# Thin chain in the row-sum bank, its copies on ScalarE, and a written-out order for the last tiles

### Which function is being tuned?

```python
# x: (2, 512, 512), ctx: (2, 1024, 512); D = 512, 16 heads of 32, HID = 2048
def xattn(xn, ctx):                         # xn = layernorm(x)
    img, txt = ctx[:, :257], ctx[:, 257:]
    q  = rms(xn @ q_w + q_b) * norm_q       # k, k_img likewise; v, v_img plain
    out = softmax(q k^T / sqrt(32)) v + softmax(q k_img^T / sqrt(32)) v_img
    return out @ o_w + o_b

def ffn(y):                                 # y = layernorm(x2)
    t = layernorm(y)[:, -1, :] @ agg_w + agg_b       # one row for each batch
    for _ in range(4):                               # the "thin chain"
        h = gelu((layernorm(t) * pn_gamma + pn_beta) @ d1_w + d1_b)
        t = t + (h @ d2_w + d2_b)
    bc = (t @ bc_w + bc_b)[:, None, :]
    gate = sigmoid(y @ gate_w + gate_b)
    return layernorm(y + gate * bc) * out_gamma + out_beta

x2 = x + xattn(layernorm(x), ctx)
result = x2 + ffn(layernorm(x2))
```

### What was edited?

The thin chain gets one unit for each of its four steps. Its product with d1 and the transposes ahead of it use the row-sum bank 6 while the unit does not; TensorE's first sum in that unit waits until VectorE has read the product (`gelu_in`). The row `t` stays in PSUM where it is summed, and VectorE takes statistics and normalizes from there. ScalarE copies `t`, the transposed hidden rows and the product with d2, which VectorE did before. Each product of the chain is issued in one piece, not in two halves. The gate tiles lie at fixed steps, five before the end of attention, and the events behind the last unit are written out in order. There, tiles 6 and 7 get their statistics and normalization one by one on VectorE, tile 7's mix moves from GpSimd to VectorE, and the last stage of every tile has two VectorE operations where it had three.

```diff
+MIX_DVE = (7,)
+F_AT = (110, 114, 117, 120, 124)
-CHUNKS = 2
+O_AT = ((34, 35), (67, 66), (101, 102))
...
     for k in range(K_STEPS):
-        at(s, 'ch_ln', 2 + k)
-        at(s + 1, 'ch_turn', 1 + k)
-        s = closed(s + 2)
+        s = 8 * (9 + k)
+        if k == 0:
+            summed(s + 1, 'ch_agg', 0)
+        behind(s + 2, 'ch_ln', 2 + k)
+        at(s + 3, 'ch_copy', 2 + k)
+        at(s + 4, 'ch_turn', 1 + k)
         for kc in range(KC):
-            at(s + kc // CHUNKS, 'ch_d1', k, kc)
-        s += KC // CHUNKS
-        at(s, 'ch_gelu', k)
-        at(s + 1, 'ch_hT', k)
-        s = closed(s + 2)
+            at(s + 5, 'ch_d1', k, kc)
+        at(s + 6, 'ch_gelu', k)
+        at(s + 7, 'ch_hT', k)
         for m in range(KC):
-            at(s + m // CHUNKS, 'ch_d2', k, m)
-        s += KC // CHUNKS
-        at(s, 'ch_sum', k)
+            at(s + 8, 'ch_d2', k, m)
         if k < K_STEPS - 1:
-            at(s, 'ch_stat', 3 + k)
-        s += 1
+            summed(s + 9, 'ch_sum', k)
...
+    plan += [('f_norm', 5), ('f_stat2', 3), ('weigh', NU - 1), ('f_gate', 4, 0), ('f_gate', 4, 1), ('f_exp', 4), ('f_sig', 4), ('f_out', 3),
+             ('o', 3, 0), ('f_turn', 5), ('x_stat', 6), ('f_stat2', 4), ('x_norm', 6),
+             ('o', 3, 1), ('x_stat', 7), ('x_norm', 7), ('f_out', 4),
+             ('f_gate', 5, 0), ('f_gate', 5, 1), ('f_turn', 6), ('f_turn', 7), ('f_exp', 5), ('f_sig', 5), ('f_mix', 5), ('f_stat2', 5),
+             ('f_gate', 6, 0), ('f_gate', 6, 1), ('f_exp', 6), ('f_out', 5), ('f_sig', 6),
+             ('f_gate', 7, 0), ('f_gate', 7, 1), ('f_exp', 7), ('f_mix', 6), ('f_stat2', 6), ('f_sig', 7), ('f_mix', 7),
+             ('f_stat2', 7), ('f_out', 6), ('f_out', 7)]
...
 JOBS = {...
-        'ch_turn': 'dve', 'ch_agg': 'dve', 'ch_d1': 'dve', 'ch_hT': 'dve', 'ch_d2': 'dve', 'ch_sum': 'dve',
+        'ch_turn': 'dve', 'ch_agg': 'act', 'ch_d1': 'dve', 'ch_hT': 'act', 'ch_d2': 'act', 'ch_sum': 'act',
...
+    for n, e in enumerate(jobs):
+        if e[0] == 'ch_d1' or e[0] == 'ch_turn' and 1 <= e[1] <= K_STEPS:
+            bank_of[n] = SUM_BANK
...  TensorE, PV
                 if c == N_ADDED:
                     if u > 0:
                         pe.wait_ge(attn_done, u)
+                    if 9 <= u < 9 + K_STEPS:
+                        pe.wait_ge(gelu_in, u - 8)
...  ScalarE
+            def ch_copy(i):
+                act.wait_ge(ch_summed, K_STEPS) if i == 2 + K_STEPS else act.wait_ge(ch_norm, i + 1)
+                act.copy(th[:, :], psum[0:32, bank_of[raw_row_job(i)], :]).then_inc(emptied_by['act'], 1)
+            def ch_hT(k):
+                job = job_at[('ch_hT', k)]
+                act.wait_ge(job_done, job + 1)
+                act.copy(hT[:].rearrange("p k n -> p (k n)"), psum[:, bank_of[job], :]).then_inc(emptied_by['act'], 1)
+            def ch_d2(k, j):
+                if j < KC - 1:
+                    return
+                job = job_at[('ch_d2', k, KC - 1)]
+                act.wait_ge(job_done, job + 1)
+                act.copy(hb[:, :], psum[:, bank_of[job], :]).then_inc(emptied_by['act'], 1)
+            def x_stat(f):
+                act.wait_ge(x2_stats, f + 1)
+                rstd(xterms[:, 0, f:f + 1], mv[:, f, 1:2], epsln[:, 0:1]).then_inc(x2_rstd, 1)
...  VectorE
-                dve.tensor_tensor(th[:, :], psum[0:32, bank_of[job], :], th[:, :], ALU.add).then_inc(emptied_by['dve'], 1)
+                dve.tensor_tensor(raw_row(3 + k), raw_row(3 + k), th[:, :], ALU.add).then_inc(ch_summed, 1)
+                dve.wait_ge(ch_summed, k + 1)
...
-                dve.tensor_tensor(z, psum[:, bank_of[job], :], rows[:, R_GATE, :], ALU.add).then_inc(emptied_by['dve'], 1)
-                dve.wait_ge(emptied_by['dve'], emptied(job)[1])
-                dve.tensor_scalar(z, z, -41.0, None, ALU.max).then_inc(z_ready, 1)
+                gate = psum[:, bank_of[job], :]
+                link(dve.tensor_tensor(gate, gate, rows[:, R_GATE, :], ALU.add))
+                dve.tensor_scalar(z, gate, -41.0, None, ALU.max).then_inc(emptied_by['dve'], 1)
+            def x_norm(f):
+                dve.wait_ge(x2_rstd, f - XS + 2)
+                dve.wait_ge(mix_done, f - NX + 1)
+                dve.tensor_scalar(x2n[:, f % NX, :], residual(f), mv[:, f, 0:1], xterms[:, 0, f:f + 1], ALU.subtract, ALU.mult)\
+                   .then_inc(x2n_last, 1)
+            def f_mix(f):
+                h, b, _ = unit(NG * (f // 2))
+                z = zt[:, f % NX, :]
+                dve.wait_ge(gate_done, f + 1)
+                dve.wait_ge(*x2n_of(f))
+                link(dve.tensor_tensor(z, z, (bcb0, bcb1)[b][:, :], ALU.mult))
+                link(dve.tensor_tensor(z, z, x2n[:, f % NX, :], ALU.add))
...  f_out
+                dve.wait_ge(f_stats, f + 1)
+                link(dve.scalar_tensor_tensor(z, z, fmv[:, f % 2, 0:1], rows[:, R_OG, :], ALU.subtract, ALU.mult))
                 dve.wait_ge(f_rstd, f + 1)
                 dve.wait_ge(x2b_ready, f + 1)
-                link(dve.tensor_scalar(z, z, fmv[:, f % 2, 0:1], frs[:, f % 2:f % 2 + 1], ALU.subtract, ALU.mult))
-                link(dve.tensor_tensor(z, z, rows[:, R_OG, :], ALU.mult))
-                dve.tensor_tensor(residual(f), z, residual(f), ALU.add).then_inc(out_ready, 1)
+                dve.scalar_tensor_tensor(residual(f), z, frs[:, f % 2:f % 2 + 1], residual(f), ALU.mult, ALU.add).then_inc(out_ready, 1)
```

More of the change, by code:

```diff
@@ L50 @@
 XS = 6
-F_EVERY = 3
-F_TAIL = 3
+MIX_DVE = (7,)
+F_AT = (110, 114, 117, 120, 124)
 LEAD = 4
@@ L189, in at, with behind @@
             post.setdefault(step, []).append(('ch_rstd', e[1]))
-    def closed(s):
-        while any((s + n + ahead) % 8 == 1 for n in range(1, KC // CHUNKS)):
-            s += 1
[L195 to L206, removed]
-    for k in range(K_STEPS):
-        at(s, 'ch_ln', 2 + k)
-        at(s + 1, 'ch_turn', 1 + k)
-        s = closed(s + 2)
-        for kc in range(KC):
-            at(s + kc // CHUNKS, 'ch_d1', k, kc)
-        s += KC // CHUNKS
-        at(s, 'ch_gelu', k)
-        at(s + 1, 'ch_hT', k)
-        s = closed(s + 2)
+    def behind(step, *e):
+        post.setdefault(step, []).append(e)
@@ new lines, in summed @@
+    def summed(step, *e):
+        behind(step, *e)
+        behind(step, 'ch_stat', e[1] + 3 if e[0] == 'ch_sum' else 2)
+        at(step + 1, 'ch_rstd', e[1] + 3 if e[0] == 'ch_sum' else 2)
+    at(67, 'ch_row')
+    at(69, 'ch_stat', 0)
+    at(70, 'ch_ln', 0)
+    at(70, 'ch_stat', 1)
+    at(71, 'ch_ln', 1)
+    at(72, 'ch_turn', 0)
+    for k in range(K_STEPS):
+        s = 8 * (9 + k)
[4 more added lines that the diff above has]
+        at(s + 4, 'ch_turn', 1 + k)
+        for kc in range(KC):
+            at(s + 5, 'ch_d1', k, kc)
+        at(s + 6, 'ch_gelu', k)
+        at(s + 7, 'ch_hT', k)
@@ L217, in make_plan @@
         for m in range(KC):
-            at(s + m // CHUNKS, 'ch_d2', k, m)
-        s += KC // CHUNKS
-        at(s, 'ch_sum', k)
+            at(s + 8, 'ch_d2', k, m)
         if k < K_STEPS - 1:
-            at(s, 'ch_stat', 3 + k)
[L223 to L228, removed]
-    at(s, 'res2')
[L231 to L239, removed]
-                     (5, ('f_exp', f)), (6, ('f_sig', f)), (8, ('f_stat2', f)), (9, ('f_out', f))):
-            older = extra.setdefault(s + n, [])
-            older.insert(1 if e == ('f_gate', f, 1) and older[:1] == [('f_gate', f, 0)] else 0, e)
-        s += F_EVERY if s < 8 * NU else F_TAIL
@@ L245, in make_plan @@
[L245 to L248, removed]
-        for n in range(2):
[L250 to L255, removed]
+            summed(s + 9, 'ch_sum', k)
+        else:
+            behind(s + 9, 'ch_sum', k)
+            behind(s + 9, 'ch_copy', 3 + k)
@@ new lines, in make_plan @@
+    s = 8 * (9 + K_STEPS) + 2
+    behind(s, 'ch_turn', 1 + K_STEPS)
+    behind(s + 1, 'ch_bc')
+    s += 4
+    at(s, 'ch_spread', 0)
+    at(s + 1, 'ch_spread', 1)
+    at(s, 'res2')
+    at(s, 'f_terms')
+    for f in range(5):
+        s = F_AT[f]
+        for n, e in ((1, ('f_norm', f)), (2, ('f_turn', f)), (3, ('f_gate', f, 0)), (4, ('f_gate', f, 1)),
+                     (5, ('f_exp', f)), (6, ('f_sig', f)), (8, ('f_stat2', f)), (9, ('f_out', f))):
+            if s + n < 8 * NU - 1:
+                older = extra.setdefault(s + n, [])
+                older.insert(1 if e == ('f_gate', f, 1) and older[:1] == [('f_gate', f, 0)] else 0, e)
@@ L256, in make_plan @@
+    for k in range(3):
+        for n in range(2):
+            if (k, n) == (2, 0):
+                behind(O_AT[k][n], 'o', k, n)
+            else:
+                extra.setdefault(O_AT[k][n], []).insert(0, ('o', k, n))
+    assert max(extra) < 8 * NU
+    for r in range(8 * NU + 2):
         if r < 8 * NU:
@@ L267, in make_plan @@
                 add('attn', r // 8 - 1)
-        if r % 8 == 1 and 8 < r <= 8 * NU + 1:
-            add('weigh', r // 8 - 1)
         t = r + ahead
@@ L280, in make_plan @@
             plan.append(e)
```

(94 more changed lines are left out.)

4 lines of the change are left out of this document (2 added, 2 removed).

### What does the profiler show before the change?

The page is one execution under the profiler, slowest core; times in us unless marked ns, Lnnn a source line. Parts: engine busy times, 40 slices in busy tenths (PEclk is TensorE's granted clock), DMA queues, the critical chain, the costliest instruction groups (busy, mean ns, idle before and its releaser), DMA issues.

```text
span 587.7 us, 9896 instructions
## 1 busy us (share of the span) xinstructions
PE 528.0 (90%) x3800; PEld 322.5 (55%) x3800; DVE 377.0 (64%) x773; ACT 305.3 (52%) x543; POOL 238.4 (41%) x142
## 2 busy tenths in 40 slices
PE   4999999697998999999999978898999989999860
PEld 3888878475754555465655544354445445554330
DVE  3488577397665666666675794466655737257766
ACT  4963467141464566266664642546543454685441
POOL 1320133020167355636663360334233526387343
PEclk9999999799998999999999988799999989799976
DMA  8975489547989687576776744242515413200001
GB/s 304 401 245 199 164 203 261 176 160 279 229 259 249 182 212 206 117 202 182 205 185 170 202 113 125 56 99 78 131 43 150 99 37 113 72 1 36 20 36 54
DMA packets 61327, 91.92 MB, mean 156 GB/s; under 512 B 4512, under 2 KB 29104, under 8 KB 60704
## 3 DMA queue, kind: packets, MB, share of 16 engines
q1 hardware_dynamic: 56848, 74.68, 45.5%
q0 software_dynamic: 3312, 14.51, 7.5%
q10 hardware_dynamic: 1120, 2.10, 1.1%
HBM read 71.87 MB, written 19.66 MB: 156 GB/s over the span
## 4 chain that ended last, share of the span: by engine, by line
PE 67%; DVE 13%; DMA 10%; ACT 5%; issue 3%; SPq 1%; POOLq 0%; POOL 0%; DVEq 0%; ACTq 0%
PE psum L734 12%; PE psum L843 11%; PE psum L807 10%; PE psum L824 10%; PE psum L848 5%; PE psum L880 5%; PE psum L969 3%; DMA qscr<-hl 3%; PE psum L934 3%; PE psum L915 2%; DMA in_wki<-wki 2%; DMA qst<-qscr 2%; DVE negt L1237 2%; PE psum L869 1%; DMA chx<-x2s 1%
## 5 line engine op out<-in xcount | busy, mean ns | idle before, releaser
L1071 ACT ACTIVATE prob<-psum 128x512 f32<-128x512 f32 x256 | 138.7, 594 | 132.1 <-PE psum L824 130.1
L1237 DVE TENSOR_REDUCE negt<-psum 128x1 f32<-128x512 f32 (+1 forms) x256 | 134.7, 547 | 60.7 <-PE psum L807 60.6
L1466 POOL TENSOR_TENSOR added<-added,prob 128x1024 f32<-128x1024 f32 x48 | 113.7, 2369 | 19.8 <-ACT prob L1071 14.8
L807 PE MATMUL psum<-kst,qst 96*128 96x512 f32 x256 | 98.1, 460 | 13.2 <-DVE negt L1237 9.1
L1463 POOL TENSOR_TENSOR added<-prob 128x1024 f32<-128x1024 f32 x16 | 38.1, 2384 | 159.1 <-ACT prob L1071 159.1
L824 PE MATMUL psum<-qst,kst 112*128 112x256 f32 x512 | 94.5, 304 | 2.3 <-ACT prob L1071 1.9
L824 PEld LDWEIGHTS psum<-qst,kst 112*128 112x128 f32 x512 | 80.0, 196 | 26.5 <-ACT prob L1071 12.3
L843 PE MATMUL psum<-prob,vring 128*32 128x256 f32 x1152 | 94.0, 411 | 0.0
L807 PEld LDWEIGHTS psum<-kst,qst 96*128 96x128 f32 x256 | 40.6, 191 | 71.6 <-issue 45.1
L1235 DVE TENSOR_REDUCE negt<-psum 128x1 f32<-128x257 f32 x128 | 53.1, 415 | 22.1 <-PE psum L807 21.9
L1416 POOL TENSOR_TENSOR ssum<-sq 128x512 f32<-128x512 f32 x6 | 8.6, 1440 | 80.1 <-ACT sq L1036 63.2
(11 more groups left out here) (157 smaller groups left out, 709.4 us busy)
## 6 DMA issues: line engine op xcount, KB each, us to landing
kst<-kscr SPq DMA_DIRECT2D x96, 256.0 KB, 5.7
vring<-vscr SPq DMA_DIRECT2D x16, 576.0 KB, 6.3
kscr<-hl SPq DMA_DIRECT2D x16, 512.0 KB, 2.8
d<-d POOLq DMA_DIRECT2D x8, 1024.0 KB, 6.9
qst<-qscr SPq DMA_DIRECT2D x48, 128.0 KB, 4.8
vscr<-vbuf SPq DMA_DIRECT2D x18, 256.0 KB, 2.9
qscr<-hl SPq DMA_DIRECT2D x8, 512.0 KB, 4.9
in_c<-ctxT SPq DMA_DIRECT2D x2, 1024.0 KB, 12.8
```

Of the source, the lines that this page charges most:

```text
L807: pe.matmul(psum[:, n % 3, :], qst[0:96, slot, jj, qt * P:(qt + 1) * P], kst[0:96, slot, jj, half * 512:(half + 1) * 512], start=True, sto ...
L1071: act.activation(prob[:, r % NP, part], score2[:, part], ACT.Exp).then_inc(exp2_done, 1)
L1237: dve.tensor_reduce(negt[:, u % 2, qt, half, HPG + j:HPG + j + 1], psum[:, n % 3, k0:512], AX.X, ALU.max, negate=True)\
L1466: pool.tensor_tensor(added[:, :], added[:, :], prob[:, r % NP, :], ALU.add).then_inc(added_done, 1)
```

### How long did it take before?

| | before |
|---|---|
| median of three executions | 587.45 us (586.84 to 589.7) |
| profiled execution, its time | 589.54 us |
| profiled execution, its span | 587.7 us |
| TensorE busy | 528.0 us (90%) |
| VectorE busy | 377.0 us (64%) |
| ScalarE busy | 305.3 us (52%) |
| GpSimd busy | 238.4 us (41%) |
| chain that ended last | PE 67%, DVE 13%, DMA 10%, ACT 5%, issue 3% |

### What was expected?

The prediction took TensorE, interrupted by the thin chain, to bound 320 to 540 us and a serial end to decide after that. Its terms: 587.45 - 15 (end) + 4.3 (gate tile) - 7 (chain), about 570 us, range 559 to 581 us.

### Did it help?

The kernel now needs 3.5% less time.

The changed kernel took 567.18 us (565.07 to 567.6, four runs), the kernel before 587.14 us (586.56 to 589.7) on the same chip: a ratio of 0.9645, 95% interval 0.9607 to 0.9683. The profiled execution took 565.07 us and its span is 563.2 us (587.7 us before). TensorE is busy for 519.2 us (528.0 before), VectorE 358.9 (377.0), ScalarE 310.3 (305.3), GpSimd 233.5 (238.4); the mean granted clock is 0.969 (0.954).

What follows compares the result with a forecast made beforehand.

Steps and rivals of the forecast that it cites:

- the two places: 320 to 540 us, where the thin chain interrupts TensorE, and the serial end from 540 us, with no attention left to fill it.
- I take 7 us, clock included: Thin chain between 320 and 540 us: fewer TensorE stalls save 7 us, with the clock's recovery counted in.
- the stalls around gelu: In the thin chain: these TensorE stalls stay, since transposes still follow gelu by one step; no separate size.
- the transposes behind the chain's sums: In the thin chain: longer distance from sum to transpose and the separate bank should remove these stalls; no separate size.
- The bank, the rows in PSUM and the copies on ScalarE: Thin chain: the separate bank helps remove sum-to-transpose stalls; ScalarE's added copies are a concern around gelu; no separate sizes.
- The end: From the last output projection's start to the span's end: 47.65 us becomes 32 us, about 15 us less.
- one more gate tile ahead of it: One gate tile with its transposes moves ahead of 540 us and is paid there, about 4.3 us.
- 19.1 us from the projection's start to the terms of the last tiles: At the end: 19.1 us pass before tiles 6 and 7's terms, because VectorE first finishes older tiles.
- the sum of 32 us behind the projection's start: New end: projections 7.1 us, gate products 10.7 us, transposes with copies about 3 us, tile 7's chain about 11 us.
- TensorE's share: In the new end: two projections 7.1 us, three gate products 10.7 us, transposes with their copies about 3 us.
- tile 7's own chain: Last piece of the new end: about 11 us, with its mix on VectorE, which also still closes tile 6.
- The strongest way to the other side: Whole d1, its row-sum wait and ScalarE's copies cost 12 us, end gains only 10: about 594 us; chance of slower 0.07.

### Why was the prediction right, and where its terms were wrong?

The forecast was 570 us (559 to 581); the kernel took 567.18 us. The direction and the two places were right. That the total came out so near was luck: the chain brought far more than forecast and the end far less, and the two errors nearly cancelled.

**The main cause: the chain's new steps in the unit.** The forecast gave the chain 7 us. With the chain part alone (new steps, the row-sum bank, rows in PSUM, copies on ScalarE; gate tiles and end as before) the kernel took 567.55 us where the old one took 587.16 us on the same chip, so it brings 19.6 us of the 22.5 us of the whole change there. Most or all of it comes with the steps: with only the steps of the chain and the output projections changed, d1 and d2 in one piece, and the gate tiles where they had been, the kernel took 573.4 us where the old one took 587.9 us on the same chip (interval of the ratio 0.9657 to 0.9825, so 10 to 20 us). In single profiles the seven units between the copies that empty units 8 and 15 out of PSUM took 182.2 us with these steps, 182.3 us with the whole chain part, and 200.5 us before the change. That the steps matter and not only the pieces being whole was shown by moving the gelu loop two steps later, with the same pieces and all distances but one kept: 595.5 us instead of 569.6 us, on two chips whose kernels before took 587.9 and 588.6 us. What the moved output projections and the whole pieces bring by themselves no run separates.

**The term that was mis-sized** is "I take 7 us, clock included". The forecast read 2.6 and 2.5 us of idle time out of two windows of 10 us and expected the stalls around gelu to stay, because the transposes still stand one step behind it. They went: the transposes behind gelu waited 5.7 us in all before the change (2.9 us for gelu, 1.9 and 0.9 us put down to VectorE) and not at all after it. The stalls that the forecast did expect to go, those of the transposes behind the chain's sums, went from 4.0 to 0.5 us. One step behind is not one length of time. In the new place the step between holds the sums of rows, and gelu with its two table loads (3.2 us) fits beside them; beside the evacuation of a unit, where it stood in the first of the four chain steps before, the same sequence with the evacuation ahead of it lasts 4.9 us, and TensorE waited 2.1 us of them. Then the clock: from 340 to 520 us the mean granted clock was 0.93 before and 0.98 after, 9.0 us of full speed, nearly as much as the 10.6 us of idle time that went from these 180 us. The forecast named the clock, but put no separate price on it.

**The bank, the rows in PSUM and the copies on ScalarE**: the forecast credited the bank with part of the gain and feared the copies. No run shows a gain of all three that is clear of noise: the kernel with new steps and none of the three took 569.6 us, with all three and the same gate tiles 567.9 us. With the gate tiles at their old steps it was 573.4 and 567.6 us, on two chips, ratios 0.9741 and 0.9663, and these intervals overlap, too; the seven units took the same time. That they are worth a few us is possible and stays open.

**The end** was given 15 us, less 4.3 us for one more gate tile ahead of it. Measured on one chip, the new end brings 2.9 us (564.69 against 567.55 us for the chain part alone; 3.9 us by the ratios). By single profiles of these two it is 9.9 us less behind unit 15 and 5.9 us more ahead of it. Two steps failed. First, 19.1 us from the projection's start to the terms of the last tiles were read as delay by VectorE's order, but VectorE was doing the work of older tiles there, which had to be done somewhere: with the old order and operations and five tiles ahead, 35.7 us followed the projection's start, against 36.1 us with the new order, so order brought nothing there. What the new end does bring seems to lie ahead of the projection: from the copy that opens the evacuation of unit 8 to the projection's start pass 196.3 us with the old order and 192.2 us with the new one, where the fifth gate product fills a wait of TensorE (3.17 us of idle time ahead of the projection with the old order, 0.43 us with the new one). Second, the sum of 32 us behind the projection's start came out at 36.1 us. TensorE's share was less than forecast: its last gate product ended 19.3 us behind that start, for a sum of 20.8 us. The term that failed is tile 7's own chain, forecast at about 11 us: 16.8 us passed from that product's end to the end of the span. Part of this is that the new order holds VectorE up at one place. It stands at the statistics of tile 5 until GpSimd has mixed it (timeline of VectorE after the change):

```profile
545.95 0.69 DVE L1217 BATCH_NORM_STATS2 fst<-zt 128x6 f32<-128x512 f32 x1 [4.70 <-POOL zt L1551]
...
546.77 0.68 DVE L1396 TENSOR_TENSOR psum<-psum,rows 128x512 f32<-128x512 f32 x1
```

It idles for 4.70 us, and only then reads tile 6's gate (L1396 at 546.77 us). TensorE made the gates of tiles 6 and 7 in one go meanwhile:

```profile
539.32 7.11 PE L988 MATMUL psum<-wg,xTt 128*128 128x512 f32 x16 [0.33 <-ACT xTt L1158]
```

Halfway through these sixteen products, at about 542.9 us, tile 6's gate was there, so it waited some 3.9 us. Tile 7's gate was there at 546.43 us and was read at 549.55 us; from that read to the end passed 13.7 us, no less than the 13.0 us before the change. No run moved these statistics, so what the hold costs the kernel is not shown.

**The strongest way to the other side** was that d1 in one piece, its wait ahead of the row sum and ScalarE's copies ahead of exponentials cost TensorE 12 us. It did not come: no wait of d1 or of the row sum for VectorE appears among TensorE's waits after the change, and TensorE waited for an exponential twice, 0.5 us at the longest. What could have made the kernel slower was another thing: the same chain with its gelu loop two steps later, 1.4% slower than before (0.7 to 2.1%).

### What carries over to other kernels?

Side work in a periodic loop has a phase. Write down, step by step, which engine has its fixed duties where, and put a piece that blocks one engine (here gelu between two table loads) where the others have work of their own; a distance counted in steps says nothing until the steps' lengths are known. Before crediting an end that got shorter, count what was moved ahead of it: here the stretch behind the last unit got 10 us shorter, and the one ahead of it 6 us longer.

### What did the runs show of the hardware?

Some VectorE operations between SBUF tiles took longer while GpSimd worked. In the kernel before, the same normalization of the thin chain took 0.53 us, and 2.42 us when a GpSimd sum ran from 339.29 us on (timeline of VectorE, then of GpSimd):

```profile
335.65 0.53 DVE L1295 TENSOR_SCALAR chx<-chx,cmv,crs 32x512 f32<-32x512 f32 x1
...
339.50 2.42 DVE L1295 TENSOR_SCALAR chx<-chx,cmv,crs 32x512 f32<-32x512 f32 x1
```

```profile
339.29 2.35 POOL L1463 TENSOR_TENSOR added<-prob 128x1024 f32<-128x1024 f32 x1 [10.29 <-ACT prob L1071]
```

A product of two SBUF tiles took 2.73 us beside GpSimd's sums (0.69 us elsewhere, as at 550.87 us), while statistics of one SBUF tile kept their 0.68 us (the kernel before, VectorE, then GpSimd, which worked without a gap from 523.07 to 531.70 us):

```profile
525.66 0.68 DVE L1179 BATCH_NORM_STATS2 fst<-zt 128x6 f32<-128x512 f32 x1
...
529.52 2.73 DVE L1384 TENSOR_TENSOR zt<-zt,rows 128x512 f32<-128x512 f32 x1
```

```profile
526.83 4.87 POOL L1466 TENSOR_TENSOR added<-added,prob 128x1024 f32<-128x1024 f32 x2
```

Reading its input from PSUM, after the change, the normalization took 0.79 us in all four steps, also at 372.81 us, inside a stretch of GpSimd's sums from 370.72 to 378.13 us:

```profile
372.81 0.79 DVE L1331 TENSOR_SCALAR chx<-psum,cmv,crs 32x512 f32<-32x512 f32 x1
```

The Trainium skill, "GPSIMD Engine Reference", section "Key points", says that GpSimd shares its SBUF interfaces with VectorE and contends with operations in a two-port mode or with two SBUF inputs. The product of two SBUF tiles agrees; whether the normalization runs in a two-port mode no row here shows. It was not the main cause here: with the rows back in SBUF, but the new steps, all six normalizations took 0.52 to 0.53 us. The four of the chain's steps stood mostly in gaps between GpSimd's sums, as at 370.36 us between sums that ended at 370.44 and began at 370.72 us.

A table load took 1.28 us in each row of the chain's steps, and the operation behind it began 0.01 to 0.02 us after its end where its input was ready. The Trainium skill, "ScalarE: Activation LUTs", section "What ACT_TABLE_LOAD costs", gives the same 1283 ns for the load and 1380 ns for a drain beside it. The load agrees; no drain shows in these rows, where the whole detour for gelu is 1.28 + 0.63 + 1.28 us.

TensorE's clock fell behind short waits. With the gelu loop two steps later TensorE waited 2.13 us for gelu at 364.5 us and 0.72 us for probabilities at 367.8 us, worked between and behind these waits, and from 370 to 375 us the granted clock was 0.51 of full speed, the lower of its two levels (1.2 and 2.4 GHz); the product with d2 took 5.55 us there instead of 3.48 us. From 340 to 520 us the mean was 0.91. Against the same chain in its better steps the idle time there cost 10.7 us more, and the clock 12.6 us more.
